# Windowed attention on one core: QK moved ahead of the first projection section in three of four slots

**Profiler page.** The page is one execution under the profiler, slowest core; times in us unless marked ns, Lnnn a source line. Parts: engine busy times, 40 slices in busy tenths (PEclk is TensorE's granted clock), DMA queues, the critical chain, the costliest instruction groups (busy, mean ns, idle before and its releaser), DMA issues. The chain is left out here.

```text
span 5470.1 us, 259650 instructions
## 1 busy us (share of the span) xinstructions
PE 5353.0 (98%) x103671; PEld 4258.8 (78%) x103671; DVE 4235.9 (77%) x8904; ACT 4085.3 (75%) x9006; POOL 3946.8 (72%) x2071
## 2 busy tenths in 40 slices
PE   7999999999999999999999999999999999799998
PEld 5777777777777777777777777777777777688887
DVE  6888888888888888888888888888888888333333
ACT  6777777777777777777777777777777777465555
POOL 5888888888888888888888888888888888200000
PEclk9999999999999999999999999999999999899999
DMA  4555555555555555555555555555555555899998
GB/s 119 155 162 157 161 157 157 159 156 162 157 160 156 158 159 155 159 157 162 156 160 156 158 159 155 161 156 162 157 158 159 155 163 149 318 422 421 422 421 337
DMA packets 498781, 1049.55 MB, mean 192 GB/s; under 512 B 98354, under 2 KB 300066, under 8 KB 498722
## 3 DMA queue, kind: packets, MB, share of 16 engines
q1 hardware_dynamic: 498722, 1048.73, 60.3%
HBM read 521.93 MB, written 314.70 MB: 153 GB/s over the span
## 5 line engine op out<-in xcount | busy, mean ns | idle before, releaser
L307 POOL TENSOR_TENSOR lg<-lg,mx 113x784 f32<-113x784 f32 x1024 | 1543.9, 1508 | 348.1 <-DVE mx L621 347.1
L615 DVE TENSOR_TENSOR lg<-s_bank,bias 113x784 f32<-113x784 f32 x1024 | 993.0, 970 | 581.9 <-PE s_bank L388 518.0
L472 ACT ACTIVATE pT<-p_bank 98x784 f32<-98x784 f32 x1024 | 843.5, 824 | 624.9 <-PE p_bank L372 595.2
L621 DVE TENSOR_REDUCE mx<-lg 113x16 f32<-113x784 f32 x1024 | 993.5, 970 | 56.9
L372 PE MATMUL p_bank<-identity,lg 113*98 113x113 f32 x8192 | 961.5, 260 | 3.7 <-ACT ou L484 2.6
L372 PEld LDWEIGHTS p_bank<-identity,lg 113*98 113x98 f32 x8192 | 839.3, 127 | 93.3 <-issue 56.5
L280 POOL TENSOR_TENSOR rs<-tok_var,minus_half 112x14 f32<-112x14 f32 x261 | 676.2, 2591 | 227.8 <-DVE tok_var L573 216.0
L295 POOL TENSOR_TENSOR acc<-acc,usq 112x896 f32<-112x896 f32 x256 | 747.8, 2921 | 0.0
L887 ACT ACTIVATE y<-bbank,c_col,a_col 128x256 f32<-128x256 f32 x812 | 457.6, 564 | 296.4 <-PE bbank L849 259.1
L388 PEld LDWEIGHTS s_bank<-kB,qT 32*49 32x49 f32 x32768 | 384.7, 118 | 358.0 <-issue 285.2
L956 DVE TENSOR_TENSOR yo<-bbank,xr 128x512 f32<-128x512 f32 x392 | 266.5, 690 | 468.3 <-PE bbank L864 264.5
(11 more groups left out here) (107 smaller groups left out, 9378.2 us busy)
## 6 DMA issues: line engine op xcount, KB each, us to landing
xr<-x_rec SPq DMA_DIRECT2D x58, 3584.0 KB, 25.2
x_rec<-rec SPq DMA_DIRECT2D x256, 784.0 KB, 5.3
va<-vv SPq DMA_DIRECT2D x1024, 192.0 KB
xs<-in_x SPq DMA_DIRECT2D x256, 392.0 KB, 4.9
rec<-in_x SPq DMA_DIRECT2D x256, 392.0 KB, 4.4
rden<-rden_rows SPq DMA_DIRECT2D x256, 392.0 KB
out<-yo SPq DMA_DIRECT2D x56, 1792.0 KB, 17.2
va<-vv SPq DMA_DIRECT2D x512, 8.0 KB
```

Of the source, the lines that this page charges most:

```text
L307: nc.gpsimd.tensor_tensor(lv, lv, mx[d % 2][:, :, None].to_broadcast([QR, NH * GP, N]), ALU.subtract).then_inc(shifted, 1)
L472: nc.scalar.activation(pT[d % 2][:, :].rearrange("p (w n) -> p w n", n=N), p_bank[0:N2, :, :].rearrange("p g (w n) -> p (g w) n", n=64)[:, ...
L615: nc.vector.tensor_tensor(lg[d][:, :, :, :], s_bank[0:QR, :, 0:GP * N2].rearrange("p j (g e) -> p j g e", g=GP), bias[:, :, None, :].to_br ...
L621: nc.vector.tensor_reduce(mx[d % 2][:, :], lg[d][:, :, :, :].rearrange("p j g (h m) -> p (j g h) m", m=N), AX_X, ALU.max).then_inc(max_rea ...
```

**Starting point.**

| what | value |
|---|---|
| median of 3 runs | 5466.32 us (5462.97 to 5467.78) |
| the profiled execution: its own time, its span | 5472.23 us, 5470.1 us |
| PE busy over the span | 5353.0 us, 98% |
| DVE, ACT, POOL busy | 77%, 75%, 72% |
| mean granted TensorE clock | 0.996 |
| line 388 (QK): matmuls | 32768, 32 in each of 1024 slots |

**Computes.**

```python
# x: (16, 112, 112, 128) f32; windows of 7 x 7 = 49 tokens, 8 heads of 16
def conv(x, w_q, w_k, w_v, w_o, b_o, rel_bias):          # x = _ln_c(image)
    xw = windows(x)                                      # (4096, 49, 128)
    q = heads(xw @ w_q) * 16 ** -0.5
    k = heads(xw @ w_k); v = heads(xw @ w_v)
    attn = jnp.einsum('bhnd,bhmd->bhnm', q, k)
    attn = jax.nn.softmax(attn + bias[None], axis=-1)
    o = jnp.einsum('bhnm,bhmd->bhnd', attn, v)
    return image(o @ w_o + b_o)

x = x + conv(_ln_c(x), ...)
t = tokens(x)
t = t + ffn(_ln_t(t), ...)     # Wx, batch norm, then y_t = sigmoid(Wx_t + y_{t-1} @ V.T)
```

**Patch.** In slots 1, 2 and 3 of each strip QK is issued directly behind the transposes, and the first projection section comes after it, ahead of the product with V. Slot 0 keeps the old order. The instructions and the semaphores are the same.

```diff
+            def first_section(s, par, d):
+                for use in range(len(SHARED)):
+                    if SHARED[use][3:] == (d, 0):
+                        shared(s, par, use)
+
             def body(half, par):
                 s = 2 * half + par
                 for d in range(DS):
...
                         mm.then_inc(t_psum, 1)
-                    for use in range(len(SHARED)):
-                        if SHARED[use][3:] == (d, 0):
-                            shared(s, par, use)
+                    if d == 0:
+                        first_section(s, par, d)
                     if exists(s):
 
                         if d == 0:
...
                         mm.then_inc(s_psum, 1)
+                    if d > 0:
+                        first_section(s, par, d)
                     if exists(late):
 
                         pe.wait_ge(p_ready, b + 1)
```

**After the run.** Change in run time: +2.2%.

The new order takes 5583.49 us (median of 4 runs, 5582.32 to 5585.47) against 5465.73 us for the kernel before (4 runs): the ratio is 1.0216, with a 95% interval of 1.0198 to 1.0234, so 117.8 us slower. The profiled execution took 5585.47 us with a span of 5583.4 us, 113.3 us above the span of before. The second phase is untouched: from its first matmul to the end it takes 780.5 us before (5470.1 less 4689.58) and 779.3 us after (5583.4 less 4804.09). The strips ahead of it take 114.5 us more, so all of the loss lies in them.

What follows compares the result with a forecast made beforehand. TensorE was taken to bound the first phase. One more end and start a slot, 0.12 us raised to 0.14 us, made 109 us over 768 slots, giving 5575 us, with a range of 5525 to 5625 us.

Steps and rivals of the forecast that it cites:

- TensorE bounds the strips: First phase: PE busy 4293.92 of 4300 us, so giving VectorE its scores 0.5 to 1.9 us sooner hardly helps.
- The cost is a change of tile size: Between whole-array and small tiles TensorE drains; loads begin only with their own matmuls, instead of 0.09 us ahead.
- Three changes in a slot before, four afterwards: Afterwards: transposes to QK, QK to section, section to V product, row sums to second section.
- The price of one end and one start more: Per slot: about 0.07 us at v's end plus 0.05 us at u's start, 0.12 us, 92 us in 768 slots.
- the v and u rows: Start to start, v takes 1.85 us for 16 matmuls and u 1.61 us for 14; loads every 0.111 and 0.112 us.
- an allowance: For the long moving operands of k and q, 0.12 us a slot was raised to 0.14 us, 109 us in all.
- k and q would pay more than v: Sections k and q, with long moving operands, were expected to cost somewhat more than 0.12 us a slot.
- At most the 6 us of idle TensorE time can be won: From 300 to 4600 us TensorE hardly waits, so an earlier QK can win at most 6 us.
- ScalarE's readers stay inside their slack: Waits of ScalarE's readers should fit their slack; ScalarE has at least 600 us free in the first phase.

**Why the prediction was right, and where two of its terms were off.**

The forecast was 5575 us, slower, and the kernel became 117.8 us slower, 5583.49 us. The main cause: TensorE bounds the strips, and in three slots of each strip the new order goes once more from whole-array work to small tiles and back, which costs 0.17 to 0.18 us a slot where nothing else interferes. With QK done as two whole-array matmuls, which leave out the scores per head, the same move of QK changed the time by 0.8 us (5596.49 to 5597.25 us). With nothing moved and one 128 by 128 transpose added in three slots, its place alone decided 107 us: 5532.04 us beside whole-array work, 5638.60 us between small tiles.

Point by point:

- TensorE bounds the strips, so an earlier QK gains nothing behind it. Right: PE stays busy 4297 of the 4300 us from 300 to 4600 us, and VectorE, which gets its scores earlier, is busy 3540 us there against 3675, in about 2.5% fewer strips.
- The cost is a change of tile size, seen in loads that do not begin ahead of their matmuls. Right: v lost its lead of 0.09 us on its first matmul, and the whole-array QK, ahead of which no change is left, gained one of 0.11 us.
- Three changes in a slot before, four afterwards, each between whole-array work and small tiles. As changes of tile size the count is right, and no load goes ahead at any of them. But the one from QK to the product with V lies between two sizes of small tiles; between whole-array work and small tiles the count goes from two to four. The price of one end and one start fits that count. QK itself takes 0.510 us with either step behind it, so what the change between the two small sizes costs is not shown.
- The price of one end and one start more, 0.12 us by the v and u rows and 0.14 us with an allowance. Too low. Without the waits of slot 3, the transposes ahead of QK grew by 0.093 to 0.096 us and the section behind it by 0.077 to 0.089 us, 0.17 to 0.18 us together. The end was put at 0.07 us by counting v's loads; v with a whole-array step behind it measures 1.748 us against 1.842, so it is 0.093 us. The start was read off u as 0.05 us, which is near what one added transpose paid (0.056 us) but not what v and k paid. The sum also slipped: 0.14 us in 768 slots make 107.5 us, where the prediction has 109 us.
- k and q would pay more than v. Hardly: k with its transposes paid 0.182 us, v with its own 0.174 us.
- At most the 6 us of idle TensorE time can be won. This step failed. In slot 3 the transposes took 0.849 us on the mean before and the first half of q 0.810 us, and without waits they take 0.775 and 0.767 us, as the run that keeps the old order and adds a transpose between QK and the product with V shows. So 0.117 us a strip, 30 us in all, came of waits, largely for VectorE's read of the section whose bank q takes; the profile counted most of it as busy time, as it lists 4.3 us of such waits from 300 to 4600 us. The longer strip ended all but some 4 us, which are the 0.017 us that QK grew by.
- ScalarE's readers stay inside their slack. Right: ScalarE waits some 250 us longer for k and q, and the profile lists no wait of PE for ScalarE from 300 to 4600 us, before or after.

The two misses nearly cancel, and that is luck: about 138 us of price (the three slots at 0.174, 0.182 and 0.183 us, against the steps without waits) less 30 us of waits that were there before and plus 4 us that are left make 112 us, and the prediction had 109 us. The spans of the two profiled executions differ by 113.3 us; the medians differ by 117.8 us, since the profiled execution of the kernel before took 6.5 us more than its median and that of the kernel after 2.0 us more.

The Trainium skill, in TensorEngine Tiling (Array Packing), Key Properties, says: "Changing tiling mode (not just tile) drains the TensorE". This trace agrees, and gives a size: 0.09 us at the end of whole-array work ahead of small tiles, 0.06 to 0.09 us at the start of whole-array work behind them.

For q, the start is what the lost lead of the loads costs. In the old order q stands behind the transposes, with no change of tile size ahead of it. In 107 of the 238 strips between 300 and 4600 us its loads go 0.095 us ahead and it takes 0.767 us; in 101 strips, largely because its bank was not free in time, they go less than 0.01 us ahead and it takes 0.856 us, as in all strips of the new order. The other strips lie in between. Why the start differs from 0.056 us (one transpose) to 0.089 us (k and q) stays open.

**What to carry to other kernels.**

When TensorE is the bound, count the changes of tile size in the order of its instructions before moving any: steps of one shape belong side by side, and a small step between steps of another shape pays about 0.15 to 0.18 us beyond its own time here. A group of weight loads whose first start coincides with its first matmul's, instead of leading it, marks such a place in the timeline, or a step that waited: q's loads did the same here where its bank was not free. And when a busy share near 100% says that there is nothing to win, compare the same step over many strips from start to start: a step that takes 0.85 us in one slot and 0.78 us in another may hold a wait that the busy time hides, and that wait will pay part of whatever is added.

**What the runs showed of the hardware.**

The price at the end of whole-array work ahead of small tiles is steady over steps that differ much: 0.093 us, within 0.001 us, at the end of 16 records of v (1.842 against 1.748 us), of 4 records of k (1.425 against 1.332 us) and of 7 transposes (0.766 against 0.673 us). I had expected it to grow with the moving length of 392 columns in k and q; it did not. The price at the start of whole-array work behind small tiles is less steady, 0.056 to 0.089 us.
